# A graph network's tail: row-tiled weight terms, Laplacian columns divided once, logs by groups, the verdict read last, and no blank matmuls

## The edit

- The two halves of the log sums are added by the matmul itself: each graph's logs are the weights and a column of two stacked identities (twice) is what moves. The half copy and its addition fall away.
- The weight terms of all four orders of a graph are one matmul against a 64-row wu of 256 columns. The even graph stands in rows 0 to 63 and the odd one in rows 64 to 127 (row tiles). ScalarE copies them from PSUM to SBUF, and VectorE adds a term to each product when it reads the product.
- LT's columns are divided by the degrees once, by GpSimd, during the main loop (divide_columns, 16 instructions); the degrees are taken in two halves for it.
- The logs are taken by groups of eight graphs inside the tail; none stand in the drain. The last unit but one gets a PSUM bank of its own for layer 2.
- The tail runs before the flag is read (verdict); the branch stands behind it, and the general way, if needed, runs the tail once more.
- The second norm's product by dinv, its bias and its final scale go to GpSimd, but for the last group.
- All keep_awake calls of the tail are gone.

```diff
@@ ScalarE
-            logs(4)
-            exp_z2(UNITS - 2, 0)
-            logs(5)
+            exp_z2(UNITS - 2, 0, z=Z0)
             exp_z2(UNITS - 1, 1)
...
-            act.wait_ge(S["s_fl"], 1)
-            general = act.value_load(flag[0:1, 0:1])
-            with act.If(general != 0):
+            def tail(T, function, first=False):
+                def logs(g):
+                    if g >= LOGBUFS:
+                        act.wait_ge(S["fold"], T["fold"] + g - LOGBUFS + 1)
+                    nc.scalar.activation(LB[:, g % LOGBUFS, :, :], PRODUCTS[:, :, GR * g:GR * g + GR], function)\
+                        .then_inc(S["log"], 1)
+                def copy_terms(k):
+                    g = k // 2
+                    act.wait_ge(S["u"], T["u"] + k + 1)
...
+                    nc.scalar.activation(half.rearrange("p (s k) w c -> p s k (w c)", k=2), QU, ACT.Copy)\
+                        .then_inc(S["uc"], 1)
...
+            act.wait_ge(S["s_p"], UNITS)
+            tail(FAST, ACT.Ln, first=True)
@@ TensorE
-                for b in range(GR):
-                    last = nc.tensor.transpose(QF[:, b, :, :].rearrange("p a c -> p (a c)"), LOGS[:, GR * g + b],
-                                               ident)
+                    for b in range(GR):
+                        last = mm(QF[:, b, :], LB[:, g % LOGBUFS, :, b], twice)
...
-            def term(o, g, w, what, lo=0, hi=GR):
-                for b in range(lo, hi, 2):
-                    last = mm(o[:, b:b + 2, :], x1t[:, g % 2, b // 2, :], wu[:, w, :], stop=what is None)
-                    if what is not None:
-                        mm(o[:, b, :], LT[:, GR * g + b, :], what[:, b, :], start=False, stop=False)
-                        last = mm(o[:, b + 1, :], LT[:, GR * g + b + 1, :], what[:, b + 1, :], start=False)
+                def weigh(k):
+                    g, pairs = k // 2, HG // 2
+                    pe.wait_ge(S["xte"], T["xte"] + g + 1)
+                    if k >= 1:
+                        pe.wait_ge(S["uc"], T["uc"] + k)
+                    for s in range(pairs):
+                        for a in range(2):
+                            rows = slice(64 * a, 64 * a + 64)
+                            last = mm(QU[:, s, a, :], x1t[rows, g % 2, pairs * (k % 2) + s, :],
+                                      wu[rows, :, :].rearrange("p w c -> p (w c)"))
+                    last.then_inc(S["u"], 1)
+                def products(o, g, what, lo=0, hi=GR):
+                    for b in range(lo, hi):
+                        last = mm(o[:, b, :], LT[:, GR * g + b, :], what[:, b, :])
+                    return last
...
-            fold(0)
-            keep_awake(4, PTPf)
-            fold(1)
-            keep_awake(9, PTPf)
...
+                fold(0)
+                if first:
+                    flag_sum()
+                fold(1)
+                fold(2)
+                transpose_x1(0)
...
+                weigh(0)
+                weigh(1)
+                if first:
+                    pe.wait_ge(S["s_fl"], 1)
+                for g in range(GROUPS):
+                    if first and g == GROUPS - 1:
+                        pe.wait_ge(S["s_fl"], 1)
+                        verdict.append(pe.value_load(flag[0:1, 0:1]))
+                    product2(g)
+                    if g == 0:
+                        transpose_x1(1)
+                        fold(3)
+                    if g + 1 < GROUPS:
+                        weigh(2 * g + 2)
+                    if g >= 1:
+                        product0(g - 1)
+                    if g + 1 < GROUPS:
+                        weigh(2 * g + 3)
+                    product1(g)
+                    if g + 2 < GROUPS:
+                        transpose_x1(g + 2)
+                    if g + 4 < GROUPS:
+                        fold(g + 4)
+                product0(GROUPS - 1)
+                product0(GROUPS)
+            tail(FAST, first=True)
+            with pe.If(verdict[0] != 0):
@@ VectorE
-            def by_degree(dst, src, g):
-                return V_.tensor_tensor(dst, src, rdeg[:, GR * g:GR * g + GR].unsqueeze(2).broadcast_to(wide), ALU.mult)
+                def take_s2(g):
+                    dve.wait_ge(S["p2"], T["p2"] + g + 1)
+                    V_.tensor_tensor(s2s, P2, US[g % len(US)][:, :, 2, :], ALU.add).then_inc(S["s2"], 1)
...
@@ GpSimd
             gather_rows(52, TILES)
+            divide_columns(0)
             block(9)
...
+            divide_columns(1)
...
+                for g in range(GROUPS):
...
+                    if g + 3 < GROUPS:
+                        times_x(g + 3)
+                    if g >= 2:
+                        finish(g - 2)
+                    if g >= 1:
+                        by_degree(g - 1)
+                        add_bias(g - 1)
```

More of the change, by code:

```diff
@@ L418, in _ @@
                             .then_inc(S["g_load"], 16)
[L420 to L424, removed]
+                store(AGAIN)
+                sp.wait_ge(S["out"], AGAIN["out"] + len(PIECES) * 16)
+            sp.wait_ge(S["out"], len(PIECES) * 16)
         @block.scalar
@@ L537, in _, with copy_x1t, squares1, root @@
[L537 to L539 removed]
+            verdict = []
+            def tail(T, function, first=False):
[4 more added lines that the diff above has]
+                        .then_inc(S["log"], 1)
+                def copy_x1t(g):
+                    act.wait_ge(S["xt"], T["xt"] + g + 1)
+                    if g >= 2:
+                        act.wait_ge(S["u"], T["u"] + 2 * g - 2)
+                    nc.scalar.activation(x1t[:, g % 2, :, :], QT, ACT.Copy).then_inc(S["xte"], 1)
+                def copy_terms(k):
+                    g = k // 2
+                    act.wait_ge(S["u"], T["u"] + k + 1)
+                    if g >= len(US):
+                        act.wait_ge(S["xc2"], T["xc2"] + g - len(US) + 1)
+                    half = US[g % len(US)][:, HG * (k % 2):HG * (k % 2) + HG, :, :]
+                    nc.scalar.activation(half.rearrange("p (s k) w c -> p s k (w c)", k=2), QU, ACT.Copy)\
+                        .then_inc(S["uc"], 1)
+                def squares1(g):
+                    act.wait_ge(S["xc1"], T["xc1"] + g + 1)
+                    if g >= 1:
+                        act.wait_ge(S["vs1"], T["vs1"] + g)
+                    nc.scalar.activation(sq1, xc1, ACT.Square).then_inc(S["sq1"], 1)
+                def root(n, k, graphs, ready, logs_done, done):
+                    act.wait_ge(S[ready], T[ready] + n + 1)
+                    nc.scalar.activation(lnv[:, k, graphs], vs[:, k, graphs], ACT.Ln, bias=epsc[:, :], scale=1.0 / F)\
+                        .then_inc(S[logs_done], 1)
+                    act.wait_ge(S[logs_done], T[logs_done] + n + 1)
+                    nc.scalar.activation(rs[:, k, graphs], lnv[:, k, graphs], ACT.Exp, scale=-0.5).then_inc(S[done], 1)
+                def root1(g):
+                    if g >= 1:
+                        act.wait_ge(S["x1"], T["x1"] + g)
+                    root(g, 0, slice(0, GR), "vs1", "lv1", "rs1")
+                def root2(n):
+                    if n >= 1:
+                        act.wait_ge(S["fin"], T["fin"] + n)
+                    root(n, 1, slice(*PIECES[n][1:]), "vs2", "lv2", "rs2")
+                def squares2(n):
+                    g, lo, hi = PIECES[n]
+                    act.wait_ge(S["xb2"], T["xb2"] + n + 1)
+                    if g >= 1 and lo == 0:
+                        act.wait_ge(S["vs2"], T["vs2"] + n)
+                    nc.scalar.activation(sq2[:, lo:hi, :], xc2s[:, g % 2, lo:hi, :], ACT.Square).then_inc(S["sq2"], 1)
+                for g in range(2):
+                    logs(g)
+                if first:
+                    degree_roots()
+                squares1(0)
+                root1(0)
+                logs(2)
+                squares1(1)
+                copy_x1t(0)
+                root1(1)
+                copy_terms(0)
+                copy_terms(1)
+                logs(3)
+                squares1(2)
+                copy_x1t(1)
+                root1(2)
+                logs(4)
+                for g in range(GROUPS):
+                    if first and g == GROUPS - 1:
+                        act.wait_ge(S["s_fl"], 1)
+                        verdict.append(act.value_load(flag[0:1, 0:1]))
+                    if g >= 2:
+                        root2(g - 2)
+                    if g + 1 < GROUPS:
+                        copy_terms(2 * g + 2)
+                    if g + 3 < GROUPS:
+                        squares1(g + 3)
+                    if g + 3 < GROUPS:
+                        root1(g + 3)
+                    if g + 1 < GROUPS:
+                        copy_terms(2 * g + 3)
+                    if g + 5 < GROUPS:
+                        logs(g + 5)
+                    if g >= 1:
+                        squares2(g - 1)
+                    if g + 2 < GROUPS:
+                        copy_x1t(g + 2)
```

(258 more changed lines are left out.)

391 lines of the change are left out of this document (94 added, 297 removed).

## The computation

```python
# x [64,128,64], adj [64,128,128] (sparse, symmetric pattern, unit diagonal pattern), float32
def layer0(x, d, W1, b1, W2, b2):                    # radial basis of 150 centres, two layers
    e = exp(-10 * (d[..., None] - 0.1 * arange(150)) ** 2)
    h = softplus(einsum('bijk,kf->bijf', e, W1) + b1) - log(2)
    w = softplus(einsum('bijf,fg->bijg', h, W2) + b2) - log(2)
    return sum(x[:, :, None, :] * w, axis=2)
def layer1(x, g, weight, bias):                      # Chebyshev polynomials of order 0 to 3
    d = sum(g, -1) ** -0.5
    L = eye - d[:, :, None] * g * d[:, None, :]
    T = [eye, L, 2 L L - eye, ...]                   # four of them
    return sum_k T[k] @ x @ weight[k] + bias
x = layernorm(x + layer0(x, adj, ...))
out = layernorm(x + layer1(x, adj, ...))
```

## The kernel as it stood

| what | us |
|---|---|
| median of 3 runs (lowest, highest) | 328.53 (327.75, 331.18) |
| the profiled execution, its own time | 328.66 |
| its span | 326.8 |
| last running product done (L1234) | 208.1 |
| first fold on TensorE | 214.9 |
| first result of layer 1 begins on TensorE | 252.8 |
| last matmul ends | 318.9 |
| TensorE, VectorE, ScalarE, GpSimd busy | 286.8, 206.1, 205.0, 140.4 |

### One profiled run, no edit

One profiled execution on the slowest core, in us unless ns is written; L12 is line 12 of the kernel. 1 busy time (PEld: TensorE's weight loads), 2 busy tenths in 40 slices (PEclk: granted clock), 3 DMA queues, 4 the chain that ended last, 5 costly groups with the idle time before them and its releaser, 6 DMA issues.

```text
span 326.8 us, 5852 instructions
## 1 busy us (share of the span) xinstructions
PE 286.8 (88%) x2067; PEld 155.3 (48%) x2070; DVE 206.1 (63%) x596; ACT 205.0 (63%) x265; POOL 140.4 (43%) x199
## 2 busy tenths in 40 slices
PE   7998695988799999999999967268899999999981
PEld 3752222112123333333333211055699999999971
DVE  4728978589973863454757996426457657574432
ACT  2368686699799999999999999603213312321112
POOL 6217777777797587600890000013334143331011
PEclk9589897699899999999999997659999999999997
DMA  6602849464534603951200000000000110111002
GB/s 207 195 2 60 155 111 87 113 95 103 101 94 92 142 17 76 147 93 27 54 0 2 0 1 2 4 2 2 0 2 1 34 34 0 34 32 34 20 15 64
DMA packets 24740, 18.41 MB, mean 56 GB/s; under 512 B 19814, under 2 KB 21302, under 8 KB 24710
## 3 DMA queue, kind: packets, MB, share of 16 engines
q1 hardware_dynamic: 21430, 11.48, 17.3%
q0 software_dynamic: 2928, 6.00, 9.7%
q10 hardware_dynamic: 352, 0.53, 0.5%
HBM read 13.90 MB, written 2.10 MB: 49 GB/s over the span
## 4 chain that ended last, share of the span: by engine, by line
PE 46%; DVE 16%; ACT 16%; issue 12%; POOL 6%; DMA 2%; ACTq 0%; POOLq 0%; DVEq 0%
PE Z L620 33%; PE PM L620 10%; ACT h L465 5%; DVE PR L1234 4%; ACT t L461 4%; ACT y L471 3%; PE Z L846 2%; DVE SRT L959 2%; POOL PT L1539 2%; POOL V L1481 1%; ACT PR L509 1%; PE PTPf L736 1%; DMA V<-in_vx 1%; DVE V L950 1%; DVE KEY L1002 1%
## 5 line engine op out<-in xcount | busy, mean ns | idle before, releaser
L1234 DVE SCALAR_TENSOR_TENSOR PR<-y,PR 128x128 f32<-128x128 f32 (+5 forms) x83 | 51.8, 633 | 36.8 <-ACT y L471 35.5
L1481 POOL DMA_INDIRECT V<-in_vx,idx x61 | 62.8, 1029 | 25.2 <-issue 17.1
L620 PE MATMUL Z<-e,cw 64*64 64x512 f32 x352 | 52.1, 664 | 3.5 <-ACT t L461 3.5
L455 ACT ACTIVATE e<-Z 128x1024 f32<-128x1024 f32 x44 | 45.2, 1027 | 9.6 <-PE Z L620 9.6
L471 ACT ACTIVATE y<-Z 128x1024 f32<-128x1024 f32 x44 | 45.6, 1036 | 7.4 <-PE Z L620 7.3
L620 PE MATMUL Z<-h,cw 64*64 64x512 f32 x352 | 49.2, 630 | 0.0
L461 ACT ACTIVATE t<-Z 128x1024 f32<-128x1024 f32 x44 | 45.6, 1036 | 4.3 <-PE Z L620 4.3
L465 ACT ACTIVATE h<-t 128x1024 f32<-128x1024 f32 x44 | 46.9, 1065 | 0.1
L620 PE MATMUL Z<-wu,h 128*128 128x128 f32 x196 | 38.0, 295 | 2.1 <-DVE y L1342 2.0
L620 PE MATMUL Z<-PT,cq 99*128 99x512 bf16 x88 | 28.8, 412 | 6.6 <-DVE PT L983 6.4
L1545 POOL TENSOR_TENSOR junk<-junk,X 128x512 f32<-128x512 f32 x8 | 10.3, 1283 | 52.2 <-DVE junk L1370 52.2
(11 more groups left out here) (193 smaller groups left out, 480.6 us busy)
## 6 DMA issues: line engine op xcount, KB each, us to landing
LT<-in_at SPq DMA_DIRECT2D x8, 512.0 KB, 5.5
PR<-in_at SPq DMA_DIRECT2D x8, 256.0 KB, 6.0
X<-V SPq DMA_DIRECT2D x122, 16.0 KB
out_y<-X SPq DMA_DIRECT2D x7, 256.0 KB, 2.6
V<-in_vx,idx POOLq DMA_INDIRECT x61, 5.0
cw<-in_c_w ACTq DMA_DIRECT2D x1, 417.5 KB, 4.4
cl<-in_c_l SPq DMA_DIRECT2D x1, 416.0 KB, 3.4
cq<-in_c_q SPq DMA_DIRECT2D x1, 288.0 KB, 5.3
```

The costliest lines, as they stand in the source:

```text
L455: nc.scalar.activation(e[:, k, :], Z0[:, :], ACT.Exp).then_inc(S["s_e"], 1)
L620: return nc.tensor.matmul(o, w, r, start=start, stop=stop)
L1234: ins = V_.scalar_tensor_tensor(dst, src, 1.0, dst, ALU.add, ALU.mult)
L1481: G.indirect_dma_start(V[:, a, :], None, vx_r, bass.IndirectOffsetOnAxis(ap=idx[:, a - FIX:a - FIX + 1], axis=0))\
```

## Timing with the edit

Run time went up by 20.3%.

| what | before | after |
|---|---|---|
| median of ten runs each, us | 330.90 (327.75 to 333.30) | 400.64 (396.48 to 407.70) |
| ratio, 95% interval | 1 | 1.203 (1.197 to 1.209) |
| profiled execution: its own time, its span | 328.66, 326.8 | 412.08, 410.3 |
| mean granted clock of TensorE over the span | 0.925 | 0.694 |

The kernel became 20% slower; 314 us were forecast. The profiled execution is one of the longer ones of the changed kernel; the ratio rests on the shorter ones, of 396.5 to 398.9 us.

The account below looks back on a forecast made before the run. TensorE was taken to bound the last 120 us. Units' end near 203.5, fill 20, groups 74, waits and verdict 7, ending 8.5 gave a span of 313, 315 as timed; predicted 314 us, 80% range 304 to 326.

Parts of the forecast that it names:

- all eight groups: Tail rounds: a group of eight graphs costs 10.3 us, about 1.1 less than the old 11.40.
- The lower clock: Tail rival: gaps without blanks keep half the groups at the lower clock, twice 10.3 each; about 350 us; slower 0.06.
- The fold: In each tail group: the fold becomes eight ordinary matmuls, estimated at 1.91 us, where it had taken 1.37.
- 74 + 7 + 8.5: Tail from first product: 74 us for eight groups, 7 for waits and verdict, 8.5 from last product to end.
- a group's terms: In each tail group: sixteen terms (3.32 us) become eight matmuls in two row halves, 1.66 if side by side.
- The pause for the flag and the branch: Before the first fold: 4.45 us of issue for the flag's read and the branch moves behind the work.
- The drain: Before the tail: logs leave ScalarE's chain, some 4.5 us with the freed bank; last product of units near 203.5 us.
- a fill: Tail's opening: a chain of one log, fold, norm, turn, terms and copies, put at 20 us at low clock.
- the saving from the logs: In the drain: logs leave ScalarE's chain, pieces of 1.12 and 0.95; some 4.5 us with the freed bank.

## Looking back

### Why the prediction was wrong

The main cause: TensorE runs the whole new tail at 1.2 GHz. In the changed kernel the rounds from 270 to 398 us show a granted clock of 0.50 and no idle time, and a round takes 20.55 us, where 10.3 were forecast. From the first product to the end of its span it took 156.0 us (254.31 to 410.3); the forecast had 89.5. Two properties of the new tail do this, each enough by itself for nearly the whole loss, and each was shown by taking it away with the other one mended. First, after the drain, in which TensorE idles and the clock falls, the new rhythm (64-column products, weight terms in two row tiles) does not raise the clock, though it keeps TensorE busy. The old tail does: without its blank matmuls it went from 0.50 to 1.00 at about 243 us and took 335.9 us in place of 330.2. With the fold packed (logs written graph by graph, so that a fold's weights are neighbouring words) and no blank matmul, the kernel stayed at 0.50 and took 397.1 us; with nothing changed beside that but the terms, put back over all 128 rows, it came to 1.00 and took 346.9. Second, the new fold lets the clock fall: its weights lie with a stride of 32 bytes, at the higher clock each load takes 334 ns and not 191, and with blank matmuls put back and the fold as it was the clock rose and fell again right behind a fold (390.7 us). Blank matmuls and packed fold together held 1.00 through the rounds and gave 329.9 us, a ratio of 0.987 (0.976 to 0.998) to the kernel before. Not separated is whether the row tiles as such or their shorter run of columns fail to raise the clock.

The Trainium skill, "TensorE: Matmul & The Clock Gate", section "Part 1: The HAM clock gate", says that "the default state is throttled, and activity releases the throttle". The runs agree that idling lowers the clock (0.56 over the 10 us of the old drain in which TensorE was busy for 1.03); but TensorE's busy time in the profile, 48.00 us of 48, did not release it here.

Point by point:

- The forecast priced all eight groups at the clock of the old rounds, 10.3 us each, and let that clock come back by itself after the pause, without blank matmuls. This was the step that failed: the clock stayed at 0.50, and a round took 20.55. The lower clock was named as a rival, for half of the groups and at about 350 us, and being slower at all had a chance of 0.06. Its price, twice 10.3 a group, came out; its reason, gaps in the rounds, did not. From 270 us on there are none, and all eight groups run slow.
- The fold was put at 1.91 us from a product of the same shape. With its strided weights it takes 4.02 at 1.00 and 4.00 at 0.50. Packed, it takes 1.93 at 1.00, as estimated. By an estimate from these, a round at the high clock with the strided fold would be 10.72 - 1.93 + 4.02 = 12.8 us, more than the old 11.40: this mis-sized term alone would have turned the gain of the folding rounds into a loss.
- The other sizes of the rounds held. With blank matmuls and the packed fold, and so with the clock at 1.00, a round takes 10.72 us; 10.3 were forecast. From the first product to the end of the span it took 88.4 us (239.95 to 328.3); the sum said 74 + 7 + 8.5 = 89.5. The row tiles do run side by side, as supposed, if not quite in full: a group's terms come to 2.04 us (7.77 less three times 1.91 for the products), where 1.66 were forecast and the old sixteen terms took 3.32.
- The pause for the flag and the branch did go: in that same run the first fold starts 2.05 us after the last running product (216.26 to 218.31, most of it the log), where it had been 6.8.
- The drain was to end near 203.5 us, 4.5 earlier. In that same run the last running product ended at 216.3, so 8 later than before; 12.8 us of forecast are lost here, and this, with a fill of 23.7 us in place of 20 (216.26 to 239.95), is why even the repaired kernel stands at 330 and not at 314. By the starts of VectorE's running products in the two traces, that run was 3.1 us behind the kernel before already ahead of any new wait (145.09 in place of 142.03), which no run explains, and 7.6 behind when the drain began (196.67 in place of 189.05). These 4.5 us are the first part, in the middle of the loop: TensorE waits for the first half of the degrees (2.6 us in that run) and then works at the lower clock for some microseconds. Putting the second half of the degrees three units later, in the changed kernel, only moved the wait, to the last block that GpSimd splits behind the division; the time was 401.3 us. The second part, some 5 us, is the drain itself, which was to become 4.5 shorter and became 0.6 longer. VectorE and GpSimd are both at work at its end. Two VectorE copies of the kernel before (start us, us, instruction), then the same ones in the kernel with blank matmuls and the packed fold, and the division of LT's columns that GpSimd does over it:

```profile
198.35 0.40 DVE L1058 COPY sqr<-sqd 64x64 f32<-64x64 f32 x2
```

```profile
206.45 2.03 DVE L1137 COPY sqr<-sqd 64x64 f32<-64x64 f32 x2
...
204.43 9.67 POOL L1593 TENSOR_TENSOR LT<-LT,rdeg 128x512 f32<-128x512 f32 x8 [24.08 <-DVE rdeg L1154]
```

  The copies take five times as long, and TensorE waits 3.0 us for them. That the division causes it is read from the overlap; no run took it away. So it isn't shown either how much of the saving from the logs is hidden behind this.

### What to carry to other kernels

Price a new matmul rhythm at both levels of TensorE's clock, and find in a trace whether this mix of matmuls has ever raised the clock, not only whether it leaves TensorE without idle time. Write what will be loaded as weights so that one matmul's weights are neighbouring words. When a kernel changes several things at once, a run with one changed line per suspect finds the two that hide each other: here each fault alone cost nearly the whole loss, so each repair alone brought at most some 7 us, and both 67.

### What the runs showed of the hardware

- A TensorE that is busy for 128 us without a gap can stay at 1.2 GHz. Row-tiled terms of 256 columns and products of 64 did not raise the clock in any of these runs; terms of 512 columns over all rows did (with the first of them, and again after a dip), and blank matmuls did. Busy in the profile doesn't mean full: the strided fold counts as busy for 4.02 us at 1.00 with matmuls that take 1.93 when packed.
- At a granted clock of 1.00, float32 weights of 128 rows and 128 columns with a stride of 32 bytes take 334 ns to load, and neighbouring ones 191; at 0.50 they take 333 and 330. So the strided fold hardly depends on the clock (4.02 and 4.00 us), and the packed one does (1.93 and 3.61). The Trainium skill, "SBUF — State Buffer", section "Door 1: The DMA port swizzle", says that an access to SBUF that crosses to a new line of 16 bytes pays a penalty. At 1.00 the direction agrees, 334 ns against 191; at 0.50 little of it shows.
- ScalarE pays for the other side: the logs of a group took 1.06 us written side by side, and 1.98 us written graph by graph. In the rounds this stood beside TensorE's work and cost nothing that shows.
